# Mixture-of-experts rows that carry their gates, and gathers that add in the DMA

**Trace summary.** How to read it: one execution, slowest core, us unless ns; L and a number is a source line. 1 busy time by engine, 2 the same in 40 slices (tenths; PEclk the granted TensorE clock), 3 DMA queues, 4 the chain that set the end, 5 groups by cost and what they waited for, 6 DMA issues and landing times.

```text
span 656.5 us, 11517 instructions
## 1 busy us (share of the span) xinstructions
PE 483.6 (74%) x2995; PEld 376.9 (57%) x3001; DVE 465.7 (71%) x1654; ACT 247.1 (38%) x714; POOL 460.8 (70%) x444
## 2 busy tenths in 40 slices
PE   8938726991999588797779788979799399986000
PEld 4626516991898255464734455556699389965000
DVE  6893834772699299999987999978677157634921
ACT  3305103771577333242422233342177347732000
POOL 3077777777777648677776668874677777777773
PEclk9775776996899598999698998997799889999555
DMA  6999215983898200010110000012299479821421
GB/s 187 308 307 297 69 47 175 282 263 108 231 290 242 58 9 25 20 29 21 53 40 16 25 24 25 25 45 85 76 277 281 136 221 288 241 76 53 128 84 48
DMA packets 125877, 85.67 MB, mean 130 GB/s; under 512 B 10270, under 2 KB 117186, under 8 KB 125826
## 3 DMA queue, kind: packets, MB, share of 16 engines
q1 hardware_dynamic: 71938, 39.45, 20.6%
q0 software_dynamic: 12288, 25.19, 13.6%
q10 hardware_dynamic: 41600, 20.45, 10.8%
HBM read 39.70 MB, written 45.35 MB: 130 GB/s over the span
## 4 chain that ended last, share of the span: by engine, by line
POOL 35%; PE 26%; DVE 17%; issue 12%; DMA 5%; ACT 2%; SPq 1%; DVEq 0%; POOLq 0%; ACTq 0%
POOL y_tok L485 21%; POOL xs_rows L472 10%; PE bank L920 6%; PE bank L942 6%; PE bank L907 5%; DMA xs_rows<-ys_out 3%; POOL w_ring L498 3%; DVE x L1317 3%; DVE hot_slots L1397 3%; PE bank L900 3%; PE bank L721 3%; DVE num_den L1401 3%; ACT xnT L533 2%; SPq L354 1%; DVE quad_stats L1058 1%
## 5 line engine op out<-in xcount | busy, mean ns | idle before, releaser
L472 POOL DMA_INDIRECT xs_rows<-xn,slots x192 | 195.6, 1019 | 93.4 <-issue 55.1
L485 POOL DMA_INDIRECT y_tok<-ys_rows,slots x192 | 189.6, 988 | 56.5 <-issue 55.2
L638 ACT ACTIVATE hT<-bank,w_ring 128x128 f32<-128x128 f32 x312 | 92.0, 366 | 112.0 <-PE bank L920 111.3
L1285 DVE COPY xsT<-bank 128x384 f32<-128x384 f32 x104 | 57.7, 555 | 69.1 <-PE bank L900 68.5
L498 POOL TENSOR_TENSOR w_ring<-qk,v_aug 128x1152 f32<-128x1152 f32 x32 | 69.6, 2176 | 36.4 <-DVE hot_slots L1397 30.2
L1279 DVE COPY w_ring<-experts 128x257 f32 x312 | 79.7, 304 | 20.8 <-issue 20.3
L920 PE MATMUL bank<-xsT,w_ring 128*128 128x128 f32 x624 | 90.3, 282 | 4.4 <-DVE xsT L1285 4.4
L907 PE MATMUL bank<-w_ring,hT 128*128 128x128 f32 x624 | 88.1, 278 | 1.2 <-ACT hT L638 1.2
L942 PE MATMUL bank<-w_ring,tri 128*128 128x360 f32 (+1 forms) x192 | 73.3, 520 | 20.4 <-POOL w_ring L498 20.2
L920 PEld LDWEIGHTS bank<-xsT,w_ring 128*128 128x128 f32 x624 | 80.8, 198 | 5.7 <-DVE xsT L1285 5.5
L907 PEld LDWEIGHTS bank<-w_ring,hT 128*128 128x128 f32 x624 | 79.0, 194 | 2.0 <-ACT hT L638 2.0
(11 more groups left out here) (163 smaller groups left out, 692.4 us busy)
## 6 DMA issues: line engine op xcount, KB each, us to landing
xs_in<-xs_rows SPq DMA_DIRECT2D x104, 192.0 KB
ys_rows<-ys_out ACTq DMA_DIRECT2D x104, 192.0 KB
xs_rows<-ys_out SPq DMA_DIRECT2D x2, 4992.0 KB, 26.4
xs_rows<-xn,slots POOLq DMA_INDIRECT x192, 2.3
y_tok<-ys_rows,slots POOLq DMA_INDIRECT x192, 2.5
out_dram<-x SPq DMA_DIRECT2D x7, 256.0 KB, 2.4
x<-in_L_attn_x_dram SPq DMA_DIRECT2D x2, 512.0 KB, 4.2
out_dram<-x SPq DMA_DIRECT2D x4, 64.0 KB, 1.6
```

The lines of the kernel that those rows point to most:

```text
L472: pool.indirect_dma_start(xs_rows[g], bass.IndirectOffsetOnAxis(slots[:, n, k:k + 1], 0), xn[:, n, :], None).then_inc(xs_scattered[g], 16)
L485: pool.indirect_dma_start(y_tok[:, g * GT + t, k, :], None, ys_rows[g], bass.IndirectOffsetOnAxis(slots[:, g * GT + t, k:k + 1], 0)).then_ ...
L638: ins = act.activation(hT[:, C % 2, u * P:(u + 1) * P], bank[2 + C % 2][:, u * P:(u + 1) * P], ACT.Gelu, bias=w_ring[:, C % RING, u, 2 * F ...
```

**Timings so far.**

| what | value |
|---|---|
| time, median of 3 runs (lowest to highest) | 658.48 us (658.18 to 660.17) |
| profiled execution: its own time; its span in the trace | 658.29 us; 656.5 us |
| busy: TensorE matmul, VectorE, GpSimd, ScalarE | 483.6, 465.7, 460.8, 247.1 us |
| first scatter to the first outer product of attention | 34 to 223 us |
| attention and the routing of passes 2 and 3 | 223 to 466 us |
| passes 2 and 3: scatter 3, gather 2, gather 3 | 466 to 648 us |

**Computes.**

```python
def ffn(x):                                   # x is a layernorm
    shared = gelu(x @ ws1 + bs1) @ ws2 + bs2
    aff = softmax(x @ Wr + br)
    vals, idx = top_k(aff, 3)
    gates = sum(one_hot(idx, 31) * vals[..., None], axis=-2)
    routed = sum over e of gates[..., e:e+1] * (gelu(x @ We1[e] + Be1[e]) @ We2[e] + Be2[e])
    return shared + routed + x

x = x + 0.5 * ffn(layernorm(x))
x = x + attn(layernorm(x))                    # causal linear attention, 16 heads of 8
x = x + 0.5 * ffn(layernorm(x))
```

**Change tried.** A scattered row grows from 128 to 160 float32 numbers: the normed row, and the token's 31 gates (zero where an expert was not chosen) and a zero. The slots that are zeroed and the chunks that are loaded grow with it; the load of the expert weights now waits for the first zeroing, and a scatter for the gates. For each chunk VectorE picks from each slot's row the gate of the tile's expert and halves it (three small operations), and ScalarE's copy of the results becomes three copies, each scaled by the slots' gates. The gathers of passes 0 and 1 add into x in the DMA; those of passes 2 and 3 write a first choice to a buffer and add the other two to it. Each gather waits until the one into the same tile has landed; four tiles take turns. VectorE's weighted adds go away; at the end it adds the buffer to x, once for each four tiles, and once for each of the last four. The gates that TensorE transposes for the expert biases of the shared part are copied out of the rows by ScalarE.

```diff
+    XC = D + RP
...
-    def scratch(name):
-        rows = [nc.dram_tensor(f"{name}{g}", [SLOT_TILES * P, D], F32, kind="Internal").ap() for g in range(GROUPS)]
+    def scratch(name, cols):
+        rows = [nc.dram_tensor(f"{name}{g}", [SLOT_TILES * P, cols], F32, kind="Internal").ap()
+                for g in range(GROUPS)]
         return rows, [r.rearrange("(c u p) d -> p c u d", u=CH, p=P) for r in rows]
 
 
-    xs_rows, xs_chunks = scratch("xs_rows")
-    ys_rows, ys_chunks = scratch("ys_rows")
+    xs_rows, xs_chunks = scratch("xs_rows", XC)
+    ys_rows, ys_chunks = scratch("ys_rows", D)
...
-        xn = sb("xn", [P, TILES, D])
+        xn = sb("xn", [P, TILES, XC])
...
-        y_tok = sb("y_tok", [P, TILES, TOPK, D])
-        y_flat = y_tok[:].rearrange("p t k d -> p (t k d)")
-        attn_rows = y_flat[:, 0:4 * D].rearrange("p (c d) -> p c d", d=D)
-        xs_in = sb("xs_in", [P, RING, CH, D])
+        y_sum = sb("y_sum", [P, TILES, D])
+        attn_rows = y_sum[:, 0:4, :]
+        xs_in = sb("xs_in", [P, RING, CH, XC])
+        gates = sb("gates", [P, GT, RP])
+        slot_gate = sb("slot_gate", [P, RING, CH])
         xsT = sb("xsT", [P, 2, CH * P])
         w_ring = sb("w_ring", [P, RING, CH, W_COLS])
         hT = sb("hT", [P, 2, CH * P])
         ys_out = sb("ys_out", [P, RING, CH, D])
 
-        zeros = ys_out[:, 0, 0, :]
+        zeros = ys_out[:].rearrange("p r u d -> p (r u d)")[:, 0:XC]
 
...
                 sp.dma_start(xs_rows[g].rearrange("(t p) d -> p t d", p=P),
-                             zeros.unsqueeze(1).broadcast_to([P, SLOT_TILES, D])).then_inc(slots_zeroed[g], 16)
+                             zeros.unsqueeze(1).broadcast_to([P, SLOT_TILES, XC])).then_inc(slots_zeroed[g], 16)
...
             zero_slots(0)
+            sp.wait_ge(slots_zeroed[0], 16)
             load(experts[:, :, 0:F], we1.rearrange("e d f -> d e f"), experts_loaded)
...
-                    wait_chunks(sp, xs_transposed, C - RING + 1, i)
+                    wait_chunks(sp, slot_gates_picked, C - RING + 1, i)
...
+            pool.memset(xn[:, :, D + E:XC], 0.0)
...
                     pool.wait_ge(slots_zeroed[g], 16)
+                    pool.wait_ge(gates_ready, q + 1)
...
             def gather(q, row):
 
-                g, t, k = q % GROUPS, row // TOPK, row % TOPK
+                g = q % GROUPS
                 if row == 0:
                     for r, n in enumerate(stored_before((q + 1) * CHUNKS)):
                         pool.wait_ge(ys_stored[r], 16 * n)
-                n = q * QUADS + t // 4
-                if row % (4 * TOPK) == 0 and n >= 2:
-                    pool.wait_ge(y_gathered[n % 2], 16 * 4 * TOPK * (n // 2))
-                pool.indirect_dma_start(y_tok[:, g * GT + t, k, :], None, ys_rows[g],
-                                        bass.IndirectOffsetOnAxis(slots[:, g * GT + t, k:k + 1], 0)
-                                        ).then_inc(y_gathered_last[t % 4] if n == 2 * TILES // 4 - 1
-                                                   else y_gathered[n % 2], 16)
+                    if q < GROUPS:
+                        pool.wait_ge(shared_out_read, QUADS * (q + 1))
+                j, k, i = row // (4 * TOPK), row // 4 % TOPK, row % 4
+                t = g * GT + 4 * j + i
+                landed = TOPK * (q * QUADS + j) + k
+                if landed:
+                    pool.wait_ge(y_landed[i], 16 * landed)
+                rows = bass.IndirectOffsetOnAxis(slots[:, t, k:k + 1], 0)
+                if q >= GROUPS and k == 0:
+                    ins = pool.indirect_dma_start(y_sum[:, t, :], None, ys_rows[g], rows)
+                else:
+                    y = (x if q < GROUPS else y_sum)[:, t, :]
+                    ins = pool.indirect_dma_start(y, None, ys_rows[g], rows, compute_op=ALU.add)
+                ins.then_inc(y_landed[i], 16)
...
-                    ins = act.activation(xn[:, n, :], x[:, n, :], ACT.Identity,
+                    ins = act.activation(xn[:, n, 0:D], x[:, n, :], ACT.Identity,
                                          bias=group_norm[8][:, t:t + 1], scale=group_norm[3][:, t:t + 1])
...
+                act.wait_ge(gates_ready, q + 1)
+                first = (q % GROUPS) * GT
+                copy(gates[:, :, 0:E], xn[:, first:first + GT, D:D + E]).then_inc(gates_copied, 1)
...
-                    copy(ys_out[:, C % RING, :, :].rearrange("p u d -> p (u d)"),
-                         bank[4 + C % 2][:, 0:CH * P]).then_inc(ys_ready, 1)
+                    wait_chunks(act, slot_gates_picked, C + 1, i)
+                    for u in range(CH):
+                        ins = act.activation(ys_out[:, C % RING, u, :], bank[4 + C % 2][:, u * P:(u + 1) * P],
+                                             ACT.Copy, scale=slot_gate[:, C % RING, u:u + 1])
+                    ins.then_inc(ys_ready, 1)
...
-                pe.wait_ge(gates_ready, q + 1)
+                pe.wait_ge(gates_copied, n + 1)
                 pe.wait_ge(sharedT_ready, (n + 1) * QUADS)
                 for j in range(QUADS):
                     ins = pe.transpose(bank[0][:, j * P:(j + 1) * P],
-                                       gates[:, q % GROUPS, 4 * j:4 * j + 4, :].rearrange("p t e -> p (t e)"),
+                                       gates[:, 4 * j:4 * j + 4, :].rearrange("p t e -> p (t e)"),
...
-                        ins = pe.transpose(bank[C % 2][:, u * P:(u + 1) * P], xs_in[:, r, u, :], ident[:])
+                        ins = pe.transpose(bank[C % 2][:, u * P:(u + 1) * P], xs_in[:, r, u, 0:D], ident[:])
...
-                first = (q % GROUPS) * GT
-                link(dve.tensor_scalar(half_gate[:, first + lo:first + hi, :], top[:, lo:hi, 0:TOPK], 0.5, None,
-                                       ALU.mult))
+                link(ins)
...
-                dve.tensor_tensor(gates[:, g, :, 0:E], probs[:, :, 0:E], chosen[:], ALU.mult).then_inc(gates_ready, 1)
+                dve.tensor_tensor(xn[:, first:first + GT, D:D + E], probs[:, :, 0:E], chosen[:], ALU.mult
+                                  ).then_inc(gates_ready, 1)
...
                     dve.tensor_copy(xsT[:, C % 2, :], bank[C % 2][:, 0:CH * P]).then_inc(xsT_ready, 1)
+                    wait_chunks(dve, ys_ready, C - RING + 1, i)
+                    for u, e in enumerate(ids[C - q * CHUNKS]):
+                        ins = dve.tensor_scalar(slot_gate[:, C % RING, u:u + 1],
+                                                xs_in[:, C % RING, u, bass.ds(e + D, 1)], 0.5, None, ALU.mult)
+                    ins.then_inc(slot_gates_picked, 1)
...
-                    k = c - (CHUNKS - 4 * RING)
-                    if q == 1 and 0 <= k < 2 * TOPK:
-                        if k % 2 == 0 and k:
-                            dve.wait_ge(dve_step, quad_step[0])
-                        quad_step[0] = mark(add_choice(0, 0, k // 2, (2 * (k % 2), 2 * (k % 2) + 1)))
-                    elif q == 1 and k >= 2 * TOPK:
-                        k -= 2 * TOPK
-                        for k in (TOPK,) if k == 0 else range(TOPK - 1 + 2 * k, TOPK + 1 + 2 * k):
-                            if k < QUAD_STAGES:
-                                quad_stage(0, 0, k)
+                    k = c - (CHUNKS - QUAD_STAGES // 2)
+                    if q == 1 and k >= 0:
+                        quad_stage(0, 0, 2 * k)
+                        quad_stage(0, 0, 2 * k + 1)
 
                 if q == 0:
                     dve.wait_ge(experts_loaded, 16 * N_EXPERT_W)
                 for c in range(CHUNKS):
                     step(q * CHUNKS + c, 0, c == 0, c == CHUNKS - 1)
 
-            def add_tiles(q, j, k, tiles):
-                for t in [(q % GROUPS) * GT + 4 * j + i for i in tiles]:
-                    ins = dve.scalar_tensor_tensor(out=x[:, t, :], in0=y_tok[:, t, k, :],
-                                                   scalar=half_gate[:, t, k:k + 1], in1=x[:, t, :],
-                                                   op0=ALU.mult, op1=ALU.add)
-                return ins
-            def add_choice(q, j, k, tiles=range(4)):
-                n = q * QUADS + j
-                if k == 0:
-                    dve.wait_ge(y_gathered[n % 2], 16 * 4 * TOPK * (n // 2 + 1))
-                return add_tiles(q, j, k, tiles)
+            def landed(n, i):
+                dve.wait_ge(y_landed[i], 16 * TOPK * (n + 1))
...
-                if k == TOPK and n >= 1:
-                    dve.wait_ge(norm_ready, n)
+                if k == 0:
+                    for i in range(4):
+                        landed(n, i)
+                    if n >= 1:
+                        dve.wait_ge(norm_ready, n)
                 if k == QUAD_STAGES - 3 and n >= 1:
                     dve.wait_ge(xa_ready, n)
-                if k < TOPK:
-                    ins = add_choice(g, j, k)
-                elif k == QUAD_STAGES - 1:
+                if k == QUAD_STAGES - 1:
```

(40 more changed lines are left out.)

**Outcome.** Slower: a run takes 10.4% more time than it did.

| | before | changed |
|---|---|---|
| time, median | 658.92 us (4 runs, 658.18 to 660.17) | 727.46 us (4 runs, 725.42 to 730.06) |
| span of the profiled execution | 656.5 us | 727.2 us |

The changed kernel is slower by a ratio of 1.104 (95% interval 1.100 to 1.108), 68.5 us.

What follows compares the result with a forecast made beforehand. GpSimd, issuing indirect transfers one after another, was taken to set the pace before and after attention, and VectorE within attention. The terms summed as 658.5 - 15 + 3 = about 646 us, between 632 and 684.

Steps and rivals of the forecast that it cites:

- GpSimd sets the pace in the scatter and gather stretches: From 34 to 223 and 466 to 648 us, GpSimd issues indirect transfers one after another; 48 take about 60 us.
- the number of transfers stays the same, so these stretches keep their length: In the GpSimd-paced stretches, one transfer costs 0.97 to 1.0 us plus 0.3 us of issue; their number stays the same.
- The sum: Whole kernel: 658.5 us less 15 us of gains plus 3 us of costs, about 646 us.
- the strongest way to the other side: GpSimd-paced stretches: adding gathers cost 0.3 us more for each of 112, 34 us, making 680 us; chance of slower 0.32.
- attention gains 14 us: In attention, 223 to 440 us, removing VectorE's 20.6 us of weighted adds gains 14 us, short matmul waits taking some back.
- the rival: Adding gathers cost GpSimd or the transfer more than plain ones: 34 us over 112 gathers, 680 us; chance of slower 0.32.
- the expert stages would slow by 0.1 to 0.3 us per chunk, mostly hidden: Expert stages: scaled copies and gate picks add 0.1 to 0.3 us per chunk; about 2 us show at attention's start.
- the larger zeroing costs about nothing: Ahead of the first scatter: zeroing, 20 us, grows a quarter but has the queue to itself, costing about 0.
- a gather's wait for a landing costs 1 us: In the gathers, waiting on the one four before may cost 1 us: landing takes 2.5 us, four issues 5 us.
- 1 us is gained at the end: At the kernel's end, removing the three adds that follow the last gather gains 1 us.

**Why the prediction was wrong.**

The kernel became slower, by 68.5 us, where 12 to 13 us of gain were forecast. The main cause is the addition in the gather itself: an indirect gather of 128 rows that adds holds GpSimd for 1.54 us, a plain one for 0.95 us, and GpSimd issues its transfers one after another. With the addition taken out of the gathers (called plain gathers below) and nothing else changed, the changed kernel took 647.25 us instead of 727.46. With the addition put alone into the 192 gathers of the kernel before, that took 769.5 us instead of 658.9, 11 us of it ahead of the first scatter, where the run also clears a buffer. With rows of half the length the adding gather still took 1.54 us and the kernel 729.4 us, so the cost does not go with the bytes.

Point by point:

- **That GpSimd sets the pace in the scatter and gather stretches** was right. Scatters 0 and 1 took 128.2 us and scatter 3 63.4 us, against 128.5 and 62.5 us before, and each gather stretch grew by its number of adding gathers: 27.6 us for 48 of them in gather 0, 21.6 and 17.4 us for 32 each in gathers 2 and 3, against 28.3 and 18.9 us by 0.59 us each.
- **That the number of transfers stays the same, so these stretches keep their length,** is the step that failed. The sum priced an adding gather like a plain one, with the issue at 0.97 to 1.0 us from rows of plain transfers. No row of the kernel before has an adding transfer, so the instruction with the largest share of the chain was given a price that nothing had measured. The prediction did name this as the strongest way to the other side, at 0.3 us for each of 112 gathers and 680 us; it was 0.59 us.
- **That attention gains 14 us** holds for the work that left VectorE, but the same addition took it back. With plain gathers attention shrank from 238.2 to 224.1 us, 14.1 us. With adding ones it was 240.7 us, since the 48 gathers of pass 1 are interleaved with attention's outer products on GpSimd. Neither the sum nor the rival had counted these: of the 80 us that the addition costs, 64 lie in gathers 0, 2 and 3 and 16.6 in attention.

The steps in attention of three kernels show it. The matmul that waits for GpSimd's outer product (busy time, mean ns, idle time before it and what ended it): the kernel before, the changed one, and the changed one with plain gathers.

```profile
L942 PE MATMUL bank<-w_ring,tri 128*128 128x360 f32 (+1 forms) x192 | 73.3, 520 | 20.4 <-POOL w_ring L498 20.2
```

```profile
L957 PE MATMUL bank<-w_ring,tri 128*128 128x360 f32 (+1 forms) x192 | 73.3, 520 | 58.7 <-POOL w_ring L507 58.7
```

```profile
L957 PE MATMUL bank<-w_ring,tri 128*128 128x360 f32 (+1 forms) x192 | 70.9, 506 | 14.7 <-POOL w_ring L507 14.5
```

TensorE waited 38 us more for GpSimd than before. GpSimd in turn stood idle before its outer products for 36.4 us in the kernel before, 30.2 of them for VectorE:

```profile
L498 POOL TENSOR_TENSOR w_ring<-qk,v_aug 128x1152 f32<-128x1152 f32 x32 | 69.6, 2176 | 36.4 <-DVE hot_slots L1397 30.2 <-PE bank L942 3.6 <-ACT qk L557 2.3
```

In the changed kernel that is 13.2 us, 10.0 of them for VectorE. So attention went, for the most part, from VectorE's pace to GpSimd's.

- **That the expert stages would slow by 0.1 to 0.3 us per chunk, mostly hidden,** was too much for three of the four passes. The transposed copies of successive chunks start 1.67 us apart before, in the changed kernel and with plain gathers alike (in pass 0: 143.78 and 145.45, 147.67 and 149.33, 144.76 and 146.43 us); it is the median of every pass in all three. VectorE's idle time before these copies fell from 69.1 us before to 51.9 us with plain gathers, ScalarE's before its Gelus from 112.0 to 81.9 us: their slack took the added work. In pass 1 the 26 copies spread over 43.5 us in the changed kernel and 44.8 us with plain gathers, against 40.9 us before, about 0.1 us per chunk; gather 0, beside it, ended later still, so it was hidden.
- **That the larger zeroing costs about nothing** was off by 3 us: the first scatter began at 37.2 instead of 33.9 us. The zeroing on the changed kernel's chain took 25.86 us instead of 22.65, 14% longer for a quarter more bytes. Whether having the queue to itself made up the difference was not tested.
- **That a gather's wait for a landing costs 1 us** was 1 to 2 us too little: such idle time was 2.0 us in the changed kernel, and with plain gathers, gathers 0 and 2 took 1.9 and 1.1 us longer than before.
- **That 1 us is gained at the end** was not seen by itself: from the last gather's record to the end it was 8.1 us before and 8.2 us with plain gathers. With adding gathers it is 5.9 us.

Taken without the price of the addition, the sum of 646 us lies beside the 647.25 us that the kernel took with plain gathers, though its parts missed by up to 3 us either way, so a part of that closeness is luck.

What stays open: what GpSimd does in the 0.59 us. An adding gather moves in 128 packets for its rows, one for each, where a plain one has 16, at both lengths of row; that points to work per row, but gathers of fewer rows were not run.

**What to carry to other kernels.**

Before work moves from a compute engine into a transfer, ask which engine makes the transfer and what the new form of it costs that engine; here attention was 14 us shorter without the VectorE adds, and the addition in the DMA cost 80 us, 64 of them where its engine already set the pace. A form of instruction that the trace does not hold has no price: multiply its uncertainty by its count on the chain before giving the sum a sign. And look beyond the stretches that an engine paces: where its work is interleaved with another stage, it can take that stage over.

**What the hardware showed that was not expected.**

A gather of 128 rows that adds takes 1.54 us on GpSimd where one that copies takes 0.94 to 0.97 us (medians), for 512-byte and 256-byte rows alike. Its rows move in one packet each, those of a plain gather eight to a packet.

In the kernel before with adding gathers and a clearing of their buffer at the start, a VectorE operation on 128 x 8 numbers, which took 0.17 us in the kernel before, lasted until GpSimd's memset beside it ended. The operation in the kernel before, then the timeline of that run, 6 to 18.5 us:

```profile
7.45 0.17 DVE L1071 TENSOR_SCALAR group_bits<-group_var 128x8 int32<-128x8 int32 x1
```

```profile
7.08 9.94 POOL L462 MEMSET y_tok<- 128x11776 f32 x1
7.25 0.17 DVE L1070 TENSOR_TENSOR group_var<-group_var,group_c 128x8 f32<-128x8 f32 x1
7.45 9.60 DVE L1072 TENSOR_SCALAR group_bits<-group_var 128x8 int32<-128x8 int32 x1
```

It began at 7.45 and ended at 17.05 us, as the memset did at 17.02, while the operation just ahead of it, with two inputs, took 0.17 us beside the same memset. The Trainium skill, "SBUF — State Buffer", section "SBUF: two separate sides", says that GpSimd and VectorE share a pair of ports that one of them holds for a whole instruction, and that of VectorE's work only some forms ask for it. The two lines agree with that; no run varied it.
